# Spreading the thresholds over the partitions: the high and the low fp16 part stacked in one operand, 32 partitions apart, one matmul in place of two

## The diff under test

`sel` and `na_t` have 128 partitions in place of 16. The high parts are written to partitions 0 to 15, the low parts to 32 to 47 of the same column range, and the rest of both tiles is set to zero once, at the start. The selector is written twice, at rows 0 to 15 and 32 to 47, each with the identity block of its rows (so row 32 + i selects what row i selects). One matmul over 128 partitions then adds high and low in the array, where before two matmuls over 16 partitions added them in PSUM. The count of `consts_set` that the engines wait for at the start goes from 9 to 11.

```diff
-        sel = sb("sel", [TPB * H, TPB * H, P], F16)
+        sel = sb("sel", [P, TPB * H, P], F16)
-        na_t = sb("na_t", [TPB * H, NA_SLOTS, 2, P], F16)
+        na_t = sb("na_t", [P, NA_SLOTS, P], F16)
+        LOW = 32
+
+        def na_rows(p, row):
+
+            n = na_t[row:row + TPB * H, bass.ds(p % NA_SLOTS, 1), :]
+            return n.rearrange("p a i -> p (a i)")
@@ scalar, na_high
-                dst = na_t[:, bass.ds(p % NA_SLOTS, 1), 0, :].rearrange("p a i -> p (a i)")
-                act.activation(dst, na_turn, ACT.Copy).then_inc(na_hi_done, 1)
+                act.activation(na_rows(p, 0), na_turn, ACT.Copy).then_inc(na_hi_done, 1)
@@ vector, na_low
-                n = na_t[:, bass.ds(p % NA_SLOTS, 1), :, :].rearrange("p a s i -> p (a s) i")
-                dve.tensor_tensor(n[:, 1, :], na_turn, n[:, 0, :], ALU.subtract).then_inc(na_split, 1)
+                dve.tensor_tensor(na_rows(p, LOW), na_turn, na_rows(p, 0), ALU.subtract).then_inc(na_split, 1)
@@ vector, start
+            dve.memset(na_t[:], 0.0).then_inc(consts_set, 1)
+            dve.memset(sel[:], 0.0).then_inc(sel_zeroed, 1)
-            dve.tensor_copy(sel[:], tail_of(ident[0:TPB * H, 0:TPB * H], P)).then_inc(consts_set, 1)
+            dve.wait_ge(sel_zeroed, 1)
+            for row in (0, LOW):
+                rows = slice(row, row + TPB * H)
+                dve.tensor_copy(sel[rows], tail_of(ident[rows, rows], P)).then_inc(consts_set, 1)
@@ tensor, spread_na
                 for it in range(TPB):
-                    for s in range(2):
-                        rhs = na_t[:, bass.ds(g % NA_SLOTS, 1), s, :].rearrange("p a i -> p (a i)")
-                        ins = pe.matmul(na[:, h % 2, it * P:(it + 1) * P], sel[:, h * TPB + it, :], rhs,
-                                        start=(s == 0), stop=(s == 1))
+                    rhs = na_t[:, bass.ds(g % NA_SLOTS, 1), :].rearrange("p a i -> p (a i)")
+                    ins = pe.matmul(na[:, h % 2, it * P:(it + 1) * P], sel[:, h * TPB + it, :], rhs,
+                                    start=True, stop=True)
```

More of the change, by code:

```diff
@@ L167, in main_path @@
         consts_set = sem("consts_set")
+        sel_zeroed = sem("sel_zeroed")
         wa_done = sem("wa_done")
@@ L486, in _ @@
                 load_chunk(0, k, False)
-            pool.wait_ge(consts_set, 9)
+            pool.wait_ge(consts_set, 11)
             pool.wait_ge(gamma_in, 32)
@@ L689, in finish_rows @@
                 act.dma_start(out_t[:, bass.ds(g * TPB, TPB), :], att_of(g)).then_inc(out_stored, 16)
-            act.wait_ge(consts_set, 9)
+            act.wait_ge(consts_set, 11)
             stand(act)
@@ L904, in _ @@
             ins.then_inc(consts_set, 1)
-            dve.wait_ge(consts_set, 9)
+            dve.wait_ge(consts_set, 11)
             dve.tensor_tensor(att[:, 0, 0, :], bias_bc[:], bias_bc[:], ALU.mult).then_inc(wa_done, 1)
@@ L1029, in sums @@
                 return ins
-            pe.wait_ge(consts_set, 9)
+            pe.wait_ge(consts_set, 11)
             turn_x(0, 0)
```

## The program it belongs to

```python
h = einsum('bnd,hde->bhne', x, W)
weight = mask * (e_src[..., :, None] + e_dst[..., None, :])      # e = h . a
weight = leaky_relu(weight, 0.01); weight = where(adj == 0, -1e9, weight)
dst = softmax(weight) @ h + bias
out = layernorm_per_head(relu(dst) + h) * gamma + beta
result = layernorm(x + out)
```

## Baseline

| | before |
|---|---|
| time, median of 3 (lowest to highest) | 2070.15 us (2066.59 to 2077.73) |
| span of the profiled execution | 2067.1 us |
| TensorE matmul busy | 1786.5 us (86%) |
| TensorE weight load busy | 1713.3 us (83%) |
| VectorE busy | 1747.1 us (85%) |
| ScalarE busy | 1495.0 us (72%) |
| GpSimd busy | 1174.4 us (57%) |
| mean DMA rate | 110 GB/s |

### One profiled run, no edit

How to read it: one execution, slowest core, us unless ns; L and a number is a source line. 1 busy time by engine, 2 the same in 40 slices (tenths; PEclk the granted TensorE clock), 3 DMA queues, 4 the chain that set the end, 5 groups by cost and what they waited for, 6 DMA issues and landing times. The chain is left out here.

```text
span 2067.1 us, 97329 instructions
## 1 busy us (share of the span) xinstructions
PE 1786.5 (86%) x34600; PEld 1713.3 (83%) x34600; DVE 1747.1 (85%) x3873; ACT 1495.0 (72%) x4267; POOL 1174.4 (57%) x1800
## 2 busy tenths in 40 slices
PE   1579899998979989998998989999899989999990
PEld 0369788898979879998987979988898989999990
DVE  1168799998989989999997989999899998999891
ACT  3577678877867868877776867788787777777642
POOL 1544566665556646656664656656565665655453
PEclk9999999999989999999999989999999999999995
DMA  7165746876764777666676776688667667667610
GB/s 133 61 120 104 127 77 119 136 124 113 127 114 80 128 121 122 120 119 107 101 132 114 113 107 92 123 136 124 118 121 121 117 95 126 125 114 119 101 34 22
DMA packets 397153, 227.62 MB, mean 110 GB/s; under 512 B 281248, under 2 KB 363936, under 8 KB 396704
## 3 DMA queue, kind: packets, MB, share of 16 engines
q1 hardware_dynamic: 325536, 119.78, 36.3%
q0 software_dynamic: 36864, 67.13, 21.8%
q10 hardware_dynamic: 34304, 34.61, 5.2%
HBM read 186.84 MB, written 34.60 MB: 107 GB/s over the span
## 5 line engine op out<-in xcount | busy, mean ns | idle before, releaser
L1024 PE MATMUL acc<-vh,g_sb 128*128 128x130 f16 x16384 | 1536.6, 225 | 133.7 <-DVE att L855 85.8
L1027 PE MATMUL acc<-vh,mt 128*128 128x65 f16 x16384 | 1513.6, 196 | 19.7 <-issue 19.7
L1027 PEld LDWEIGHTS acc<-vh,mt 128*128 128x128 f16 x16384 | 1319.1, 100 | 21.6 <-issue 21.5
L1024 PEld LDWEIGHTS acc<-vh,g_sb 128*128 128x128 f16 x16384 | 1083.3, 99 | 162.3 <-issue 90.3
L791 DVE SCALAR_TENSOR_TENSOR g_sb<-na,bcol,mt 128x512 f16<-128x512 f32 x1184 | 821.5, 742 | 3.6
L628 ACT ACTIVATE ramp<-na,bcol_steep 128x512 bf16<-128x512 f32 x864 | 530.9, 720 | 140.2 <-PE na L1009 100.4
L638 ACT ACTIVATE scrap<-a,neg_half 128x1024 bf16<-128x1024 f16 x256 | 298.9, 1168 | 97.0 <-DMA a<-in_adj 85.3
L789 DVE TENSOR_TENSOR g_sb<-ramp,mt 128x512 f16<-128x512 bf16 x864 | 307.2, 420 | 46.3 <-PE acc L1027 33.8
L371 POOL TENSOR_TENSOR vh<-hb,hu_out 128x260 f32<-128x260 f32 x258 | 160.0, 641 | 173.0 <-ACT hu_out L585 161.8
L855 DVE SCALAR_TENSOR_TENSOR att<-e,cw,t 128x64 f32 (+1 forms) x512 | 191.5, 434 | 25.1 <-DVE e L849 23.9
L380 POOL TENSOR_TENSOR vh<-vh 128x260 f32 (+1 forms) x256 | 164.9, 666 | 53.0 <-ACT vh L610 29.5
(11 more groups left out here) (87 smaller groups left out, 1866.3 us busy)
## 6 DMA issues: line engine op xcount, KB each, us to landing
a<-in_adj POOLq DMA_DIRECT2D x256, 256.0 KB, 6.3
hu_in<-scratch_hu SPq DMA_DIRECT2D x32, 544.0 KB, 4.3
xin<-in_x SPq DMA_DIRECT2D x130, 128.0 KB, 4.0
x_res<-in_x SPq DMA_DIRECT2D x32, 512.0 KB, 5.3
out<-att ACTq DMA_DIRECT2D x32, 512.0 KB, 5.1
scratch_hu<-hu_out ACTq DMA_DIRECT2D x32, 408.0 KB, 8.6
scratch_hu<-hu_out ACTq DMA_DIRECT2D x32, 136.0 KB, 4.2
mt<-a SPq DMA_TRANSPOSE x256, 4.8
```

The source lines that it names most:

```text
L1024: pe.matmul(out[:, 0:2 * E1], gg, v[:, part, :, :].rearrange("p f e -> p (f e)"), start=(jt == 0 and part == 0), stop=False, skip_group_ch ...
L1027: ins = pe.matmul(out[:, 2 * E1:RW], mm, v[:, part, 1, :], start=False, stop=(jt == JT - 1 and part == 1), skip_group_check=True)
```

## Timing with the edit

About level: a run takes 0.27% more time than it did.

| | before | after |
|---|---|---|
| time, median of 14 runs each | 2071.39 us (2066.59 to 2078.13) | 2077.65 us (2074.37 to 2084.84) |
| ratio, 95% interval | | 1.0027 (1.0014 to 1.0039) |
| span of the profiled execution | 2067.1 us | 2076.6 us |
| mean granted TensorE clock | 0.953 | 0.942 |
| TensorE weight loads, matmuls | 34600 | 34088 |

A forecast was written before the change was run, and what follows sets the result against it. TensorE and VectorE were taken to limit the 128 units in turns. Half the TensorE saving (-17 us) plus 1.2 us at the start gave about -16 us, perhaps 2 us returned to clock dips: 2056 us, range 2038 to 2073 us.

The forecast's parts named there:

- I count half, 17 us: Over the 128 units, only about half of the saved TensorE time shortens the kernel, a gain of 17 us.
- the 103 us: VectorE's waits that go back to TensorE, over 26 groups: 4 us a group, room for the whole saving.
- 34.6 us: TensorE time saved over 128 units by taking out 4 of 8 matmuls of each spread.
- 0.27 us a unit: In each spread, eight matmuls take 0.54 us; four should take 0.27 us, however many partitions they read.
- 2 us back to clock dips: Of the gain of about 16 us, perhaps 2 us is lost again to dips of the granted clock.
- strongest way to the other side: Longer TensorE idle lowers its clock: 32 groups lose 36 us against 17 gained, 2088 us; slower by over 0.5%: 0.08.
- One copy more: At the start, the second selector copy costs 1.2 us; the zeroing falls into the wait for the constants.

## Review

### Why the prediction was wrong

Forecast were 2056 us and a gain of 0.7%, from less TensorE work of which half counts. Measured were 2077.65 us against 2071.39, a loss of 0.27% (0.14 to 0.39%).

**The main cause of the missing gain: the freed TensorE time buys nothing that the runs can show, because VectorE sets the pace.** The kernel works in 128 units (512 rows of one head), four to a group. In a group in which TensorE's program has no backward branch, VectorE is busy for 55.6 of 58.8 us, and four units of TensorE made shorter by 2.0 us together brought 0.19 us. Issuing each of the four matmuls that spread a unit's thresholds (the spread) three times, which makes a unit as long as before the change, gave 0.9945 (0.9925 to 0.9966) of the time before, and five times, 0.87 us more in each unit than the change, gave 0.9954 (0.9935 to 0.9972). The changed kernel itself gave 0.9943 (0.9930 to 0.9957) once it was as free as these two of the stops described next. So up to 0.87 us more in each of 128 units, 111 us of TensorE's time, did not show beyond the noise.

**The step that failed: "I count half, 17 us".** The prediction took the 103 us in which VectorE waits for what follows TensorE as room for the saving, and counted half of 34.6 us as gained. That room is not spread over the units: 75 of the 103 us lie from one unit ahead of to three units behind TensorE's backward branches. In place of 17 us gained the runs showed none, and it was not the placement described next that hid a gain: with those stops taken out of both kernels, the one with the change took 2059.12 us and the one without it 2054.15 us, 0.9943 and 0.9917 (0.9900 to 0.9935) of before.

**A cost that the prediction did not have: where the loops lie in TensorE's program.** TensorE's program for the units has three loops over eight units each, and nine times it branches back. At each of these branches TensorE stands for 3.8 to 6.5 us. If the loop starts 9 to 25 instructions ahead of one position modulo 256, it then does 2 to 10 matmuls, stands again for 2.0 to 3.3 us, and runs longer at the lower of its two clock levels (8.3 us behind such a branch after the change, 4.0 us behind one without the second stop). Eight instructions less in each unit moved the starts of the loops from 221, 36 and 113 to 205, 209 and 219 modulo 256, and the second stop came at nine branches in place of five. Moving the changed program by 80 instructions that run once, with no unit changed, took all nine away and 18.5 us off the median (2059.12 against 2077.65); moving it by exactly 256 brought them back, with units 16 to 107 in 1412.2 us (1413.0 unmoved). By the Trainium skill (Advanced Engine Details and Errata, ISA Cache) instructions are cached in lines of 16 KB, 256 instructions. The trace agrees with that size, with 290 loads that sum to 4.75 MB and stops at one position modulo 256 (228 to 232).

**Why it is slower and not merely the same stays open in part.** In the two traces the 13.3 us that units 16 to 107 lost are all in the groups with a branch (+16.2 us, the others -2.9), which have the second stop eight times of eight after the change and four times before. That makes the placement the obvious cause of the loss, but the moved kernels do not bear it out. Moving took 0.83% (17.0 us) off the kernel before, with its five second stops, and 0.84% off the changed one, with its nine; the change is still 5.0 us slower, after 6.3. The kernel before with only the matmuls of the low part left out, whose loops start at 205, 209 and 219 too and which had all nine second stops, took 0.9999 of the time before (0.9980 to 1.0017), the change 1.0027. So a few microseconds seem to be a cost of the change itself, wherever its loops lie, though the intervals leave room for none. Less work on TensorE is not that cost: the changed kernel with its four matmuls issued three and five times has as much TensorE work as before or more, no second stop, and still took 0.9945 and 0.9954, against 0.9917. All kernels with the change have the longer start in common: TensorE's first matmul comes 1.9 us later (19.8 and 17.9 us; moved, 19.3 and 17.3). VectorE is also busy for 15.6 us longer after the change (moved, 13.3), 12.6 us of it in the 512 instructions that combine `att` (458 and 434 ns each), but not with the matmuls issued five times (1748.8 us, 1747.1 before). No run isolates any of these.

**The removed work was undersized, without effect.** Forecast were 0.27 us a unit by equal shares of the eight matmuls; the way past them fell by 0.42 us. The four matmuls over 16 partitions that the kernel without the low part has took 0.45 us, four over 128 partitions 0.25 us: going over to 16 partitions and back had a price of its own.

**The clock.** The prediction gave 2 us back to clock dips; TensorE was at its lower level for 241 us after the change, 193 before. Its strongest way to the other side named longer idle stretches that bring the clock down, at 32 groups and 2088 us. The clock did fall longer, 8.3 us in place of 5.7 behind a branch, at eight of 23 groups. But there it followed the second stop, not the longer idle time at the branch: moved by 80, the kernel had the longer idle time (5.05 us, 4.21 before the change) and only 4.0 us of low clock.

**The start.** One copy more cost 1.25 us, as forecast (1.2). The first unit came 4.2 us later in these traces, 2.0 us between the two moved kernels; both were back within 16 units.

### What to carry to other kernels

A change in the number of instructions of a loop's body also moves every loop behind it. Before believing a difference under 1% in a kernel with long unrolled loops, move both programs by instructions that run once, until neither has such stops, and compare again: here 17 us came off each, and the difference stayed. Look for an idle stretch ended by "issue" a few instructions behind a backward branch. And ask of freed time on a busy engine what it is worth in a stretch without special events: here TensorE, busy for 86%, did not set the pace; VectorE, busy for 85%, did.

### What the runs showed of the hardware that was not expected

- The way past four matmuls of 128 columns was 0.45 us over 16 partitions and 0.25 us over 128. From the last sum to the first matmul of the spread it is 0.126 us against 0.029, from the last one of the spread to the next 0.144 against 0.056. The Trainium skill (TensorEngine Tiling (Array Packing), Key Properties) says that a change of the tiling mode drains TensorE; a pause at both ends agrees with it, but no run here shows whether matmuls over 16 partitions run in another mode.
- A backward branch over eight units held TensorE's sequencer for 3.4 to 4.9 us, nine times; with the following stop of 2.0 to 2.8 us it makes a group of four units of the changed kernel 7.7 us longer than one without a branch (66.5 against 58.8).
- Stops of 1.2 to 3.3 us that end for "issue" also come in the middle of a loop, up to 3518 instructions behind its start, at the same position modulo 256 (227 to 233, all 13 in units 16 to 107 of eleven traces).
- 256 semaphore increments moved TensorE's first matmul from 19.8 to 40.4 us, 80 of them left it at 19.3.
